# The hidden products of consecutive pairs interleaved on TensorE, and attention's last transposes moved into the values' bank

**Profiler page.** How to read it: one execution, slowest core, us unless ns; L and a number is a source line. 1 busy time by engine, 2 the same in 40 slices (tenths; PEclk the granted TensorE clock), 3 DMA queues, 4 the chain that set the end, 5 groups by cost and what they waited for, 6 DMA issues and landing times.

```text
span 3207.7 us, 47421 instructions; the slowest of 8 cores (3180.4 to 3207.7 us)
## 1 busy us (share of the span) xinstructions
PE 3120.7 (97%) x15800; PEld 1433.7 (45%) x15800; DVE 1980.9 (62%) x2810; ACT 1026.7 (32%) x1855; POOL 226.7 (7%) x429
## 2 busy tenths in 40 slices
PE   7998999999999999999999999999999999999999
PEld 2443444444444444444444444444444444444444
DVE  5532188867674577767877777547777113477773
ACT  4543244323331233334343333213333101144420
POOL 0000000001000010000000001000000000000000
PEclk9999999999999999999999999999999999999999
DMA  8679756687868578786657877656776886567365
GB/s 256 183 165 173 168 117 120 124 159 151 165 140 239 118 150 161 147 176 137 130 114 143 166 157 160 154 196 143 148 141 127 280 295 191 145 171 178 83 141 139
DMA packets 253003, 517.15 MB, mean 161 GB/s; under 512 B 37968, under 2 KB 156128, under 8 KB 243808
## 3 DMA queue, kind: packets, MB, share of 16 engines
q0 software_dynamic: 61200, 235.43, 41.1%
q1 hardware_dynamic: 188912, 268.21, 28.3%
q10 hardware_dynamic: 2656, 10.49, 1.0%
HBM read 606.03 MB, written 121.40 MB: 227 GB/s over the span
## 4 chain that ended last, share of the span: by engine, by line
PE 84%; DMA 6%; DVE 5%; issue 3%; ACT 2%; DVEq 0%; SPq 0%; ACTq 0%; POOLq 0%
PE p_f L757 43%; PE p_f L733 11%; PE p_gm L625 7%; PE p_f L967 6%; PE p_f L852 3%; PE p_sr L852 2%; PE p_o L852 2%; PE p_o L811 2%; PE p_f L911 2%; DMA d_g<-s_gs 1%; DMA s_slab<-h_in 1%; PE p_o L911 1%; PE p_sr L911 1%; PE p_PT L685 1%; DMA s_R<-d_hid 1%
## 5 line engine op out<-in xcount | busy, mean ns | idle before, releaser
L757 PE MATMUL p_f<-s_F,s_slab 128*128 128x512 bf16 x4784 | 1063.1, 380 | 3.4 <-DVE s_slab L1257 3.0
L757 PEld LDWEIGHTS p_f<-s_F,s_slab 128*128 128x128 bf16 x4784 | 461.7, 98 | 546.1 <-issue 11.3
L757 PE MATMUL p_f<-s_F,s_blk 128*128 128x512 bf16 x2384 | 537.5, 382 | 7.6 <-DVE s_F L1218 3.4
L757 PEld LDWEIGHTS p_f<-s_F,s_blk 128*128 128x128 bf16 x2384 | 230.1, 98 | 282.1 <-issue 19.1
L625 PE MATMUL p_gm<-s_wm,s_xa 128*128 128x512 bf16 x1408 | 314.0, 385 | 20.3 <-ACT s_kv L1591 10.3
L967 PE MATMUL p_f<-s_R,s_slab 128*128 128x512 bf16 x1024 | 224.6, 381 | 4.4 <-DMA s_R<-d_hid 4.4
L733 PE MATMUL p_f<-s_blk,s_slab 128*128 128x512 bf16 x944 | 221.5, 379 | 5.9 <-ACT s_tm L1680 4.6
L625 PEld LDWEIGHTS p_gm<-s_wm,s_xa 128*128 128x128 bf16 x1408 | 138.6, 99 | 194.8 <-issue 36.2
L1691 ACT ACTIVATE s_stA<-s_tm,s_cst 128x512 bf16<-128x512 f32 x188 | 134.5, 720 | 241.5 <-DVE s_tm L1309 146.3
L1290 DVE TENSOR_TENSOR s_tm<-p_f,s_tm 128x512 f32<-128x512 f32 x64 | 44.2, 691 | 223.5 <-PE p_f L757 223.5
L1691 ACT ACTIVATE s_stA<-p_f,s_cst 128x512 bf16<-128x512 f32 x62 | 42.6, 687 | 372.7 <-PE p_f L757 372.4
(11 more groups left out here) (228 smaller groups left out, 3775.9 us busy)
## 6 DMA issues: line engine op xcount, KB each, us to landing
s_slab<-h_in POOLq DMA_DIRECT2D x156, 512.0 KB, 7.2
s_ksp<-d_kv SPq DMA_DIRECT2D x192, 256.0 KB, 6.4
s_blk<-h_in POOLq DMA_DIRECT2D x76, 512.0 KB, 7.0
s_slab<-w_in POOLq DMA_DIRECT2D x54, 512.0 KB, 6.1
s_F<-d_frm SPq DMA_DIRECT2D x10, 1920.0 KB, 18.2
d_hid<-s_stA SPq DMA_DIRECT2D x32, 512.0 KB, 3.4
s_slab<-d_w POOLq DMA_DIRECT2D x16, 1024.0 KB, 10.3
d_frm<-s_stA SPq DMA_DIRECT2D x30, 384.0 KB, 4.3
```

Of the source, the lines that this page charges most:

```text
L757: mm = t.matmul(bank, wt[:, j * 128:(j + 1) * 128], s_F[i // 16][form][:, j * 512:(j + 1) * 512], start=(start and j == 0), stop=(j == 15) ...
```

**Timings so far.**

| what | value |
|---|---|
| median of 3 runs | 3206.74 us (3206.42 to 3550.63) |
| the profiled execution's own time | 3209.25 us |
| its span on the slowest core (core 0) | 3207.7 us |
| spans of the 8 cores | 3180.4 to 3207.7 us |
| mean granted TensorE clock of the cores | 0.992 (core 0) to 0.996 |
| busy on core 0 over the span | PE 3120.7 us (97%), DVE 1980.9 us (62%), ACT 1026.7 us (32%), POOL 226.7 us (7%) |
| PE busy, 609 to 1340 us (pairs of the first half) | 716.99 of 731 us, clock 0.99 |
| PE busy, 1340 to 1770 us (end of them, the W steps, the next pairs) | 419.21 of 430 us, clock 0.99 |
| PE busy, 1770 to 2508 us (pairs of the second half) | 728.85 of 738 us, clock 1.00 |
| chain of waits, share of the span | PE 84%, of which the pairs' products (L757) 43%; DMA 6%; DVE 5% |

**Reference program.**

```python
def _L0_attn_ref(x, norm1_scale, norm2_scale, w_qkv, w_out, w_gate, b_gate, pos_bias, w_ffn_gate, w_ffn_up, w_ffn_down, offsets):
    ...
    xn = _rmsnorm(x, norm1_scale)
    q, k, v = jnp.split(xn @ w_qkv, 3, axis=-1)          # 16 heads of 64
    src = jnp.clip(t_idx[:, None] - offsets[None, :], 0, None)   # 44 fixed offsets
    scores = jnp.einsum('bhnd,bhnod->bhno', q, k[:, :, src, :]) * scale + pos_bias.T[None, :, None, :]
    alpha = jax.nn.softmax(jnp.where(invalid[None, None], -jnp.inf, scores), axis=-1)
    out = jnp.einsum('bhno,bhnod->bhnd', alpha, v[:, :, src, :])
    x = x + out * jax.nn.sigmoid(xn @ w_gate + b_gate) @ w_out
    xn2 = _rmsnorm(x, norm2_scale)
    return x + jax.nn.silu(xn2 @ w_ffn_gate) * (xn2 @ w_ffn_up) @ w_ffn_down

def _L0_ffn_ref(x, w1_w, w1_s, w2_w, w2_s, h1_w, h1_s, h2_w, h2_s, w3_w, w3_s):
    h = jax.nn.silu(_tlin(x, w1_w, w1_s)) * _tlin(x, w2_w, w2_s)   # 1024 -> 4096
    h = jax.nn.gelu(_tlin(h, h1_w, h1_s), approximate=False)       # 4096 -> 4096
    h = jax.nn.gelu(_tlin(h, h2_w, h2_s), approximate=False)       # 4096 -> 4096
    return _tlin(h, w3_w, w3_s)                                    # 4096 -> 1024

xn = _layernorm(x)      # x: 2 x 8192 x 1024 float32
return x + _L0_attn_ref(xn, ...) + _L0_ffn_ref(xn, ...)
```

**Patch.** Three things. (1) The two transposes at the end of an attention unit (gT) wrote into the bank that also takes the transposes of queries and keys; they now write into the unused second half of the bank of the values' product, stand one point later, and no longer wait for the copies of the queries' and keys' transposes (nor do those wait for gT). (2) The products of consecutive pairs are interleaved: P1, P5 and P2 of pair g+1 are issued between P3, P7 and P4 of pair g, the order of a pair becomes P1 P5 P2 P6 P3 P7 P4, two alternating banks take the product sums that start with P1, and VectorE does three additions a pair instead of five while ScalarE does two plain copies more. (3) The sums S2 and S4 are written in place, each kind of quarter has its own fixed block or ring of blocks (A11 has a single one), the quarters are loaded in the order A22, A12, A21, A11, the stores and reloads of activations are split up and partly issued by ScalarE, and only two H steps a half (instead of four) offer no points to the attention.

```diff
-    quiet = {first_point[s] + n for s, (kind, _, i) in enumerate(STEPS) if kind == "H" and i in (14, 15, 16, 17) for n in range(5)}
+    quiet = {first_point[s] + n for s, (kind, _, i) in enumerate(STEPS) if kind == "H" and i in (15, 16) for n in range(5)}
...
-        put(att_t, base[u] + 11, "gT", u)
-        put(att_a, base[u] + 11, "gcopy", u)
-        put(att_s, base[u] + 12, "store", u)
+        put(att_t, base[u] + 12, "gT", u)
+        put(att_a, base[u] + 12, "gcopy", u)
+        put(att_s, base[u] + 13, "store", u)
...
+    p_gT = p_av[:, 256:512].bitcast(BF16)[:, 0:256]
...
-    pA, pB = p_f[0][:, 0:512], p_f[0][:, 512:1024]
-    pXY = [p_f[1][:, 0:512], p_f[1][:, 512:1024]]
+    pU = [p_f[0][:, 0:512], p_f[0][:, 512:1024]]
+    pV, pQ = p_f[1][:, 0:512], p_f[1][:, 512:1024]
...
+    W_RING = ((0, 1, 2, 3, 4, 5), (0, 3, 2, 1, 6, 7))
+    X_RING = ((6, 7, 8), (8, 4, 5))
+    ROLE = ({"S": (2,), "A11": (3,), "A21": (4, 6), "A22": (5, 7, 8), "A12": (0, 1)},
+            {"S": (2,), "A11": (1,), "A21": (6, 8), "A22": (7, 4, 5), "A12": (0, 3)})
+
+    def sits(g, what):
+
+        at = ROLE[g // 32][what]
+        return at[g % 32 % len(at)]
...
+            gone = {"A22": [th(g, "P4")], "A12": [th(g, "P3")], "A21": [th(g, "P7")],
+                    "A11": [th(g, "P1"), vs(g, "S2")], "S": [th(g, "P6"), vs(g, "S4")]}
+            for what, free in gone.items():
+                b = sits(g, what)
+                free_h[g, what] = occ[b]
+                if what != "S":
                     landed[b] += 16
                     land_h[g, what] = (q_b[b], landed[b])
...
         def gT(u):
             t.wait_ge(v_fin, 2 * (u + 1))
-            t.wait_ge(a_qk, n_qk(min(u + 2, NU)))
-            if u:
-                t.wait_ge(a_gt, u)
             for c in range(2):
-                mm = t.transpose(p_T[:, 768 + c * 128:768 + (c + 1) * 128], s_gd[:, c * 128:(c + 1) * 128], s_id[:, :])
+                mm = t.transpose(p_gT[:, c * 128:(c + 1) * 128], s_gd[:, c * 128:(c + 1) * 128], s_id[:, :])
             mm.then_inc(t_gt, 1)
 
...
-                t.wait_ge(v_fin, 2 * (u - 1) + 1)
+                t.wait_ge(a_gt, u)
...
-            if u >= 2:
-                t.wait_ge(a_gt, u - 1)
...
-        def pair(g, s):
+        def first(g):
             r, i = g // 32, g % 32
-            X, Y = pXY[g & 1], pXY[1 - (g & 1)]
-            p0 = first_point[s]
-            attend(p0)
             t.wait_ge(*land_h[g, "A11"])
+            if i >= 2:
+                t.wait_ge(*ah(g - 2, "C21"))
+            elif i == 0:
+                t.wait_ge(a_f, 32 * (r + 1))
+            product(g, "P1", pU[g & 1], "A11", "B11")
+
+        def fifth(g):
+            r, i = g // 32, g % 32
+            t.wait_ge(*vs(g, "S1"))
             if i:
-                t.wait_ge(a_h, a_out(g - 1, "C11"))
-            else:
-                t.wait_ge(a_f, 32 * (r + 1))
-            product(g, pA, "A11", "B11")
-            attend(p0 + 1)
-            t.wait_ge(v_s, 4 * g + 1)
-            if i:
-                t.wait_ge(v_e, 5 * (g - 1) + 2)
+                t.wait_ge(*ve(g - 1, "C12"))
             else:
                 t.wait_ge(v_f, 64 * (r + 1))
-            product(g, X, "S1", "T1")
-            t.wait_ge(v_s, 4 * g + 2)
+            product(g, "P5", pV, "S", "T1")
+
+        def second(g):
+            r, i = g // 32, g % 32
+            t.wait_ge(*land_h[g, "A12"])
             if i:
-                t.wait_ge(v_e, 5 * (g - 1) + 4)
-            product(g, pB, "S2", "T2")
+                t.wait_ge(*ve(g - 1, "C11"))
+            else:
+                t.wait_ge(v_f, 64 * (r + 1))
+            product(g, "P2", pQ, "A12", "B21")
+
+        def fourth(g):
+            t.wait_ge(*land_h[g, "A22"])
+            t.wait_ge(*ve(g, "C22"))
+            product(g, "P4", pU[g & 1], "A22", "T4", start=False)
+
+        def pair(g, s):
+            i = g % 32
+            p0 = first_point[s]
+            if i == 0:
+                first(g)
+                fifth(g)
+                second(g)
+            attend(p0)
+            t.wait_ge(*vs(g, "S2"))
+            t.wait_ge(*ah(g, "P1"))
+            product(g, "P6", pU[g & 1], "S", "T2", start=False)
+            t.wait_ge(*vs(g, "S4"))
+            t.wait_ge(*ah(g, "P5"))
+            product(g, "P3", pV, "A12", "B22", start=False)
+            attend(p0 + 1)
+            if i < 31:
+                first(g + 1)
             attend(p0 + 2)
-            t.wait_ge(v_s, 4 * g + 3)
-            if i:
-                t.wait_ge(v_e, 5 * (g - 1) + 5)
-            product(g, Y, "A21", "T3")
+            t.wait_ge(*vs(g, "S3"))
+            t.wait_ge(*ah(g, "U2"))
+            product(g, "P7", pU[g & 1], "A21", "T3", start=False)
             attend(p0 + 3)
-            t.wait_ge(*land_h[g, "A12"])
-            t.wait_ge(a_h, a_out(g, "P1"))
-            product(g, pA, "A12", "B21", start=False)
-            t.wait_ge(*land_h[g, "A22"])
-            t.wait_ge(v_e, 5 * g + 1)
-            product(g, pB, "A22", "T4")
-            attend(p0 + 4)
-            t.wait_ge(v_s, 4 * g + 4)
-            t.wait_ge(v_e, 5 * g + 3)
-            product(g, X, "S4", "B22", start=False)
+            if i < 31:
+                fifth(g + 1)
+            if i == 15:
+                fourth(g)
+                attend(p0 + 4)
+                second(g + 1)
+            elif i < 31:
+                second(g + 1)
+                attend(p0 + 4)
+                fourth(g)
+            else:
+                attend(p0 + 4)
+                fourth(g)
 
...
-                t.wait_ge(a_h, a_out(NP - 1, "C11"))
-                t.wait_ge(v_e, 5 * (NP - 1) + 4)
+                t.wait_ge(*ah(NP - 1, "C21"))
             elif G == 1:
-                t.wait_ge(v_e, 5 * (NP - 1) + 5)
+                t.wait_ge(*ve(NP - 1, "C12"))
...
-        def sums_early(g):
+        def sum_1(g):
             v.wait_ge(*land_h[g, "A21"])
             v.wait_ge(*land_h[g, "A22"])
-            release(free_h[g, "S1"])
-            v.tensor_add(blk[b_h[g, "S1"]], blk[b_h[g, "A21"]], blk[b_h[g, "A22"]]).then_inc(v_s, 1)
+            release(free_h[g, "S"])
+            v.tensor_add(blk[sits(g, "S")], blk[sits(g, "A21")], blk[sits(g, "A22")]).then_inc(v_s, 1)
+
+        def sum_3(g):
             v.wait_ge(*land_h[g, "A11"])
-            release(free_h[g, "S2"])
-            v.wait_ge(v_s, 4 * g + 1)
-            v.tensor_sub(blk[b_h[g, "S2"]], blk[b_h[g, "S1"]], blk[b_h[g, "A11"]]).then_inc(v_s, 1)
-            v.tensor_sub(blk[b_h[g, "A21"]], blk[b_h[g, "A11"]], blk[b_h[g, "A21"]]).then_inc(v_s, 1)
-
-        def sum_late(g):
-            v.wait_ge(*land_h[g, "A12"])
-            release(free_h[g, "S4"])
-            v.wait_ge(v_s, 4 * g + 2)
-            v.tensor_sub(blk[b_h[g, "S4"]], blk[b_h[g, "A12"]], blk[b_h[g, "S2"]]).then_inc(v_s, 1)
-
-        def last_out(g):
-            v.wait_ge(t_h, 7 * g + 7)
-            v.wait_ge(v_e, 5 * g + 3)
-            v.tensor_add(t1, pXY[g & 1], t1).then_inc(v_e, 1)
+            v.wait_ge(*vs(g, "S1"))
+            v.tensor_sub(blk[sits(g, "A21")], blk[sits(g, "A11")], blk[sits(g, "A21")]).then_inc(v_s, 1)
+
+        def sum_2(g):
+            v.wait_ge(*th(g, "P5"))
+            v.wait_ge(*vs(g, "S1"))
+            v.tensor_sub(blk[sits(g, "S")], blk[sits(g, "S")], blk[sits(g, "A11")]).then_inc(v_s, 1)
+
+        def sum_4(g):
+            v.wait_ge(*th(g, "P2"))
+            v.wait_ge(*vs(g, "S2"))
+            v.tensor_sub(blk[sits(g, "A12")], blk[sits(g, "A12")], blk[sits(g, "S")]).then_inc(v_s, 1)
+
...
+        def out_12(g):
+            v.wait_ge(*th(g, "P3"))
+            v.wait_ge(*ah(g, "U2"))
+            v.tensor_add(t3, pV, t3).then_inc(v_e, 1)
+
+        def out_22(g):
+            v.wait_ge(*th(g, "P7"))
+            v.wait_ge(*ah(g, "P5"))
+            v.tensor_add(t2, pU[g & 1], t2).then_inc(v_e, 1)
+
+        def out_11(g):
+            v.wait_ge(*th(g, "P2"))
+            v.wait_ge(*ah(g, "P1"))
+            v.tensor_add(t1, pQ, t1).then_inc(v_e, 1)
 
         def pair(g, s):
             r, i = g // 32, g % 32
-            X, Y = pXY[g & 1], pXY[1 - (g & 1)]
             p0 = first_point[s]
-            if i:
-                last_out(g - 1)
+            if i == 0:
+                sum_2(g)
+                out_11(g)
+                sum_4(g)
             attend(p0)
-            if 0 < i <= 16:
-                forms_h(g - 1)
+            if 1 <= i <= 16:
+                t32_of(g - 1)
             if i == 16:
-                rebuild(r, "T2", "T1")
-            sum_late(g)
+                v.wait_ge(*ah(g - 1, "C21"))
+                form_4(n_t(g - 1), in_place(1, 15)["B21"], in_place(1, 15))
+            if i < 31:
+                sum_1(g + 1)
+            out_12(g)
             attend(p0 + 1)
-            v.wait_ge(t_h, 7 * g + 3)
-            v.wait_ge(a_h, a_out(g, "P1"))
-            v.tensor_add(t1, pB, t1).then_inc(v_e, 1)
+            if i < 31:
+                sum_3(g + 1)
```

(243 more changed lines are left out.)

144 lines of the change are left out of this document (79 added, 65 removed).

**After the run.** Change in run time: -0.35%.

Of 9 runs the median is 3197.49 us (3195.27 to 3685.36). Against the kernel before, run beside it, the ratio is 0.9965, with a 95% interval of 0.9954 to 0.9977: about 11 us are gained. (Disturbed executions are left out of the ratio on both sides; with them in, the medians can't be compared.)

The account below looks back on a forecast made before the run. TensorE was taken as the limit, with no matmul removed, so only idle time could be won: 3206.7 - 19 - 3 + 2 + 6 = 3193 us. It predicted 3192 us, 3165 to 3225 in 8 of 10 cases.

Parts of the forecast that it names:

- attention's last transposes: Before these transposes TensorE waited 21.3 us in 12 waits for VectorE's gated values; one point later, 19 us come off.
- earlier reload: Last reload of activations, 4.4 us of wait, is issued earlier for three of its four parts; 3 us come off.
- the ends of the halves: At each half's end the next stage's first product waits for the last product's gelu: about 1 us each, 2 added.
- late loads of the weight quarter A11: One block, free after S2, leaves 14 us before next pair's P1; most pairs pass, a few stall: 6 us added.

**Why the prediction was nearly right in its total and wrong in three of its terms.**

The prediction took off 19 us for attention's last transposes and 3 for an earlier reload, added 2 for the ends of the halves and 6 for late loads of the weight quarter A11, and came to 3192 us. Measured were 3197.49 us and a ratio to the kernel before of 0.9965 (0.9954 to 0.9977), 11 us less than before where 14 or 15 were forecast. The direction and the largest term held. The other three terms were to cost 5 us together, and the rest of the change did cost some 6 (0.9965 against 0.9945 with the attention's part alone); but each of the three was wrong, so that this sum fits is luck.

**The main cause of the gain.** Before, TensorE stood 18.1 us (mean of the 8 cores, 14.3 to 21.3) ahead of the attention's last transposes (gT) until VectorE had made the gated values. In the changed kernel, where they stand one point later in the program, this wait is zero on every core. With this part of the change alone the kernel took 3193.21 us, ratio 0.9945 (0.9931 to 0.9959), 15.5 us less on the average core, counted from the first product of the W steps to the end: some 12.5 us of waits and 3 us in which TensorE was busy. The busy time falls because matmuls behind a long wait ran slowly (32 of them took 9.57 us behind the one of 4.7 us, instead of 7.07, with the granted clock at 0.50 for the first 4 us). The point did it: with the new bank and without the old waits, but at the old point, 13.6 us of the waits stayed and the ratio was 0.9997 (0.9987 to 1.0006). The new bank is what makes the point possible, since the later point in the old bank, with the old waits, deadlocks. The Trainium skill (PSUM — Partial Sum Buffer, PSUM bank collisions raise a hardware error) says that two engines must not use one bank on the same partitions at once, disjoint columns included. The change respects this by waits alone: gT waits until VectorE has read the values' sums, and the next values' product until ScalarE has copied gT. No run here shows what a collision would do.

**Why the whole change gained less than that part.** With the pairs interleaved and the attention as it was, the kernel took 3211.36 us, ratio 1.0004 (0.9993 to 1.0015): the interleaving and what comes with it win nothing. They do take away waits (a third of those for the gated values, 12.2 us are left, and the 3.0 us ahead of the scores), but pay with new ones: 7.8 us at the end of the first half, 2.9 for gelus and 2.6 for S1 in short waits, 1.9 more around the exchange of h1 for h2. (0.9945 and 0.9965 have intervals that overlap, 0.9931 to 0.9959 and 0.9954 to 0.9977; that the pairs alone stay at 1.0004 speaks for the difference being real.)

**The ends of the halves, the step that failed most.** The prediction put them at 1 us each: the wait is 7.8 us at the end of the first half, the same on all cores. It read only TensorE's side (the first product of the next stage needs the last gelu) and priced the wait as one gelu; ScalarE's own program puts an attention unit's exponentials ahead of that gelu, and these wait for VectorE and need two table loads of 1.28 us. The Trainium skill (ScalarE: Activation LUTs, What ACT_TABLE_LOAD costs) gives 1283 ns for a load, which every switch to another set of functions pays, and 1.38 us more for a drain with it. The trace agrees on the load, with 1.28 us at each of the two switches, and shows no such drain: the gelu's load began 0.02 us after the exponentials' last instruction had ended (1437.73 and 0.19, then 1437.94), and the gelu 0.01 us after its load. On top of the wait the next 12 matmuls took 4.7 us (1.87 and 2.80) instead of the 2.9 (1.03 and 1.89) of the same matmuls in the kernel before, and the granted clock was at half behind the wait. The kernel before (first fence), then stretches of the changed kernel:

```profile
1437.88 1.03 PE L733 MATMUL p_f<-s_blk,s_slab 128*128 128x512 bf16 x4
1438.75 1.89 PE L733 MATMUL p_f<-s_slab 128*128 128x512 bf16 x8
```

```profile
1424.00:1432.00 8.00, 7.66 (x52) 3.49 (x48) 6.12 (x7) 3.02 (x5) 0.98 (x2) 1.00 0.94 206
1440.00:1442.00 2.00, 1.93 (x5) 0.75 (x6) 1.61 (x2) 0.00 (x0) 0.00 (x0) 0.50 0.98 351
1442.00:1444.00 2.00, 2.00 (x7) 0.77 (x6) 0.86 (x2) 0.00 (x0) 0.00 (x0) 0.61 0.07 27
1444.00:1446.00 2.00, 2.00 (x11) 0.91 (x10) 0.00 (x0) 0.47 (x1) 0.00 (x0) 1.00 0.00 0
```

(Core 5 of the changed kernel: start and end, length, busy us of PE, its weight loads, DVE, ACT and POOL, then the granted clock, DMA share, GB/s.) With the gelu put ahead of the exponentials the wait fell to 1.0 us, the very figure that was forecast. At the end of the second half no such wait was seen in the changed kernel, as TensorE there waits longer, 4.7 us on average, for a slab of weights; with the attention's part undone three cores did wait there for the last gelu, 1.1 us each. So the 1 us was right for that end, and the 7.8 us belong to the end where exponentials stand just ahead of the last gelu.

**The reload.** The prediction took off 3 us because three of four loads of activations start earlier. The wait that they ended, 3.5 us on average, is indeed gone, and one of 4.7 us for the first slab of weights of w3, which GpSimd's queue brings, stands in its place: +1.2 instead of -3. TensorE needs both before that product, and taking time off the one that ended last wins only down to the other. Whether the slab lands later than before because the reloads now overlap with it was not tested.

**A11.** The prediction feared that the single block of this quarter would make P1, the product that reads it, wait, and added 6 us. In the profiled execution of the changed kernel no product waited for a load of a quarter; on the slowest core the longest of those loads took 13.9 us to land (16.7 on another), where the estimate had 14 us of room. The mechanism is there nevertheless: with the gelu moved, P1 waited 2.3 us for A11 on one core, whose load took 14.3 us, and its 16 matmuls then took 5.3 us instead of 3.6; another core waited 1.1 us, and one 1.7 us with both edits described below. So the term was right in kind and too large: a few us on single cores, not 6 on each.

A wait that the prediction did not have came from the stores: VectorE stood in front of S2 for the landing of a store of the forms (8.8 us on the slowest core, 4.1 us of it passed on to TensorE). On that core, between 600 and 1440 us:

```profile
DVE s_stB L1259 <- DMA d_frm<-s_stB: 9.3, 2, 8.8
```

With two buffers for these forms and the last gelu moved, so that this wait and the one at the end of the half are both gone, the kernel took 3193.37 us, ratio 0.9943 (0.993 to 0.9956), which is 0.0022 or some 7 us below the change as it is; the two intervals just touch. The gelu moved alone gave 0.9956 and the two buffers alone 0.996, with intervals that overlap that of the change itself (0.9965), so how the gain divides between them is not settled. Together they speak for these two new waits as most of what kept the whole change behind its attention part.

Around the exchange of h1 for h2 nothing was won: 8.7 us of waits of TensorE before, 10.6 after. After, they stand behind VectorE's rebuilding of a form, which waits for a reload (12.6 us on the slowest core). I left open whether a different order of VectorE's work there would help.

**What to carry to other kernels.**

A piece of work that waits for a late engine can be moved by one slot of its schedule; here this gave the whole gain. If a shared buffer forbids the move, look for free room in another bank, and check which waits then fall away. When a change makes an engine wait for the last output of a stage, price it from the program of the engine that makes this output (what stands ahead, which tables it loads), not from the duration of the instruction. And a wait for a store's landing in an in-order program holds up all that stands behind it when one store is late. A second buffer takes that wait away (here it was gone on all cores), though alone it moved the time by no more than the noise.

**What was not expected of the hardware.**

- A single store can land late: with both edits VectorE waited 19.4 us for one of 64 KB on one core, and in the runs with the interleaved pairs up to 12.8 us for stores of the forms, most of them between 700 and 730 us of the span (one of 10.6 us at 828 us), while on other cores and in other executions the same waits are absent. In the changed kernel four cores also waited 5.5 to 6.3 us for a store of gated values near 1410 to 1440 us. What loads the DMA engines there was not looked into.
- A wait of 7.8 us cost about 9.6: behind it the granted clock was 0.50 (1.2 GHz) for 2 us and back at 1.00 within 4 us. Behind the 0.98 us wait at the same place, in the run with the gelu moved, 4 matmuls took 1.02 us, full speed.
